# Packing the last half tiles of two feed-forward weights, and moving a head's similarity weight from the query norms to the key norms

### What does this kernel compute?

```python
# feed-forward, run after each attention; d, h = 256, 704
x1 = x @ quantize(w1).T
x2 = x @ quantize(w2).T
y = (sigmoid(x1) * x2) @ quantize(w3).T
...
# attention B; H, DK, DV = 16, 64, 128
queries, keys, values = l2norm(queries), l2norm(keys), l2norm(values)
sim = einsum('bhid,bhjd->bhij', queries, keys)
r = 1.0 / (exp(ls_iaw) + 1.0)[None, :, None, None]
attn = square(relu(1.0 - r * (1.0 - sim)))
aggr = einsum('bhij,bhjd->bhid', attn, values)
```

### What does the change do?

The last 64 columns of the second up weight are copied into the empty half of the last tile of the first, so that one group of matmuls gives both products, in the lower and the upper 64 partitions of one bank; what follows works on 64 partitions in that tile. In attention B the key sums are multiplied by the square of 1 + exp(ls_iaw) in the instruction that takes their max, and the query norms are no longer multiplied by the head's weight.

```diff
+HF = FF - (NF - 1) * P
+NUP = 2 * NF - 1
...
-        head = sb("head", [P, 4, H])
+        head = sb("head", [P, 5, H])
...
+        def rows_of(f):
+            return HF if f == NF - 1 else P
+
+        def ups(n, w):
+
+            v, f = divmod(n, NF)
+            return NUP * v + 2 * f + (w if f < NF - 1 else 0) + 1
...
-                    act.wait_ge(up_mm, 2 * n + 1)
+                    act.wait_ge(up_mm, ups(n, 0))
...
-                    act.activation(fsig[:, f % 2, 0:n_tok], bank[f % 2][:, 0:n_tok], ACT.Sigmoid).then_inc(sig_set, 1)
+                    r = rows_of(f)
+                    act.activation(fsig[0:r, f % 2, 0:n_tok], bank[f % 2][0:r, 0:n_tok], ACT.Sigmoid).then_inc(sig_set, 1)
...
             ternary(1)
             ternary(2)
+            dve.wait_ge(wq_set, 3)
+            dve.tensor_copy(w12q[:, 0, :, FF:FP], w12q[:, 1, :, (NF - 1) * P:FF].bitcast(F32)).then_inc(wq_set, 1)
             normalise(2)
...
             dve.tensor_scalar(head[:, 2, :], head[:, 1, :], -1.0, 1.0, ALU.mult, ALU.add).then_inc(r_set, 1)
+            dve.tensor_tensor(head[:, 4, :], head[:, 0, :], head[:, 0, :], ALU.mult).then_inc(r_set, 1)
...
-                    dve.wait_ge(up_mm, 2 * n + 2)
+                    dve.wait_ge(up_mm, ups(n, 1))
...
-                    dve.tensor_tensor(hid[:, f % 2, 0:n_tok], bank[2 + f % 2][:, 0:n_tok], fsig[:, f % 2, 0:n_tok], ALU.mult).then_inc(hid_set, 1)
+                    r = rows_of(f)
+                    right = bank[2 + f % 2][:, 0:n_tok] if r == P else bank[f % 2][r:2 * r, 0:n_tok]
+                    dve.tensor_tensor(hid[0:r, f % 2, 0:n_tok], right, fsig[0:r, f % 2, 0:n_tok], ALU.mult).then_inc(hid_set, 1)
...
             def queries_normalised(p):

                 dve.wait_ge(qpow_set, p + 1)
-                inv = qinv[:, :].rearrange("p (t h) -> p t h", h=2)
-                dve.tensor_tensor(inv, inv, head[:, 1:2, 2 * p:2 * p + 2].broadcast_to([P, TO, 2]), ALU.mult).then_inc(qr_set, 1)
-                dve.wait_ge(qr_set, p + 1)
...
-                dve.tensor_scalar(kvss[:, 0:8], bank[KSS_BANK][:, KSS_AT:KSS_AT + 2 * TB], NORM_EPS ** 2, None, ALU.max).then_inc(kmax_set, 1)
+                if p == 0:
+                    dve.wait_ge(r_set, 4)
+                dve.scalar_tensor_tensor(kvss[:, 0:8].rearrange("p (j h) -> p j h", h=2),
+                                         bank[KSS_BANK][:, KSS_AT:KSS_AT + 2 * TB].rearrange("p (j h) -> p j h", h=2), NORM_EPS ** 2,
+                                         head[:, 4:5, 2 * p:2 * p + 2].broadcast_to([P, TB, 2]), ALU.max, ALU.mult).then_inc(kmax_set, 1)
...
-                    for w in range(2):
+                    for w in range(2 if f < NF - 1 else 1):
...
-                                                 part[:, (f % 3) * S + t * P:(f % 3) * S + (t + 1) * P], w3q[:, f, :],
+                                                 part[0:r, (f % 3) * S + t * P:(f % 3) * S + (t + 1) * P], w3q[0:r, f, :],
...
-            pe.wait_ge(wq_set, 3)
+            pe.wait_ge(wq_set, 4)
```

More of the change, by code:

```diff
@@ L203, in program @@
             "ksq_set", "k_hi_set", "k_lo_set", "qsq_set", "v_copied", "vsq_set", "silu_set", "gate_set"))
-        (qred_set, qmax_set, qpow_set, qr_set, qn_set, qt_hi, qt_lo, q_zero) = (sem(n) for n in (
-            "qred_set", "qmax_set", "qpow_set", "qr_set", "qn_set", "qt_hi", "qt_lo", "q_zero"))
+        (qred_set, qmax_set, qpow_set, qn_set, qt_hi, qt_lo, q_zero) = (sem(n) for n in (
+            "qred_set", "qmax_set", "qpow_set", "qn_set", "qt_hi", "qt_lo", "q_zero"))
         (kmax_set, vred_set, vmax_set, kpow_set, vpow_set, bias_set, scale_set) = (sem(n) for n in (
@@ L606, in high @@
                         act.wait_ge(dn_mm, (NF - 1) * v + f - 2)
-                    act.activation(big_hi[:, (f % 3) * S:(f % 3) * S + n_tok], hid[:, f % 2, 0:n_tok], ACT.Copy).then_inc(hi_set, 1)
+                    r = rows_of(f)
+                    act.activation(big_hi[0:r, (f % 3) * S:(f % 3) * S + n_tok], hid[0:r, f % 2, 0:n_tok], ACT.Copy).then_inc(hi_set, 1)
                 for f in range(NF):
                     n = NF * v + f
-                    act.wait_ge(up_mm, 2 * n + 1)
+                    act.wait_ge(up_mm, ups(n, 0))
                     if n >= 2:
                         act.wait_ge(hid_set, n - 1)
-                    act.activation(fsig[:, f % 2, 0:n_tok], bank[f % 2][:, 0:n_tok], ACT.Sigmoid).then_inc(sig_set, 1)
+                    r = rows_of(f)
+                    act.activation(fsig[0:r, f % 2, 0:n_tok], bank[f % 2][0:r, 0:n_tok], ACT.Sigmoid).then_inc(sig_set, 1)
                     if f:
@@ L889, in low @@
                     dve.wait_ge(hi_set, n + 1)
-                    dve.tensor_tensor(big_lo[:, (f % 3) * S:(f % 3) * S + n_tok], hid[:, f % 2, 0:n_tok],
-                                      big_hi[:, (f % 3) * S:(f % 3) * S + n_tok].bitcast(F32), ALU.subtract).then_inc(lo_set, 1)
+                    r = rows_of(f)
+                    dve.tensor_tensor(big_lo[0:r, (f % 3) * S:(f % 3) * S + n_tok], hid[0:r, f % 2, 0:n_tok],
+                                      big_hi[0:r, (f % 3) * S:(f % 3) * S + n_tok].bitcast(F32), ALU.subtract).then_inc(lo_set, 1)
                 for f in range(NF):
```

### What did one profiled run look like?

One profiled execution on the slowest core, in us unless ns is written; L12 is line 12 of the kernel. 1 busy time (PEld: TensorE's weight loads), 2 busy tenths in 40 slices (PEclk: granted clock), 3 DMA queues, 4 the chain that ended last, 5 costly groups with the idle time before them and its releaser, 6 DMA issues.

```text
span 300.1 us, 4770 instructions; the slowest of 8 cores (296.7 to 300.1 us)
## 1 busy us (share of the span) xinstructions
PE 256.0 (85%) x1623; PEld 214.4 (71%) x1623; DVE 214.3 (71%) x504; ACT 155.2 (52%) x315; POOL 139.8 (47%) x132
## 2 busy tenths in 40 slices
PE   7699653999987799689899797998969989898895
PEld 5468422766655588579799696798967989897784
DVE  7957890867835859865778958869787696857544
ACT  9643201555763144225776458267582676846242
POOL 9810296000000209772868479293892938361300
PEclk9979655799999999799999799799997999999998
DMA  6968994000004301420001303004030000000001
GB/s 165 237 219 120 122 129 55 2 4 3 3 1 148 133 0 24 151 109 0 1 2 22 137 0 122 3 0 159 0 123 2 0 3 0 0 2 0 0 3 35
DMA packets 7767, 16.83 MB, mean 56 GB/s; under 512 B 1280, under 2 KB 3840, under 8 KB 7744
## 3 DMA queue, kind: packets, MB, share of 16 engines
q1 hardware_dynamic: 6960, 15.42, 19.6%
q10 hardware_dynamic: 784, 1.11, 2.9%
HBM read 13.06 MB, written 0.26 MB: 44 GB/s over the span
## 4 chain that ended last, share of the span: by engine, by line
PE 37%; DVE 25%; issue 10%; DMA 9%; POOL 8%; ACT 8%; ACTq 0%; DVEq 0%; POOLq 0%; SPq 0%
PE psum L1453 8%; PE psum L1108 6%; DMA qs<-mT 5%; PE psum L1304 4%; DMA ffn_raw<-in_w 4%; PE psum L1479 3%; DVE attn L932 3%; DVE kst L939 3%; PE psum L1208 3%; PE psum L1225 2%; ACT qs L490 2%; PE psum L1188 2%; POOL ninv L447 2%; DVE big_lo L890 2%; POOL kvinv L443 2%
## 5 line engine op out<-in xcount | busy, mean ns | idle before, releaser
L803 DVE CUSTOM_DVE_ANT_0 xn<-psum,maskrow 128x512 f32<-128x512 f32 (+1 forms) x64 | 27.4, 487 | 12.8 <-PE psum L1188 12.3
L634 ACT ACTIVATE relu<-psum,bias,scale 128x256 f32<-128x256 f32 x64 | 31.9, 569 | 6.5 <-PE psum L1440 4.8
L404 POOL TENSOR_TENSOR w_lo<-w_raw,w_hi 128x512 fp32r<-128x512 f32 (+1 forms) x24 | 29.3, 1233 | 11.8 <-DVE w_hi L872 11.8
L567 ACT ACTIVATE U<-psum 128x512 f32<-128x512 f32 (+1 forms) x48 | 22.0, 530 | 23.3 <-PE psum L1213 23.3
L1453 PE MATMUL psum<-attn,vsb 128*128 128x256 f32 x128 | 33.6, 410 | 0.0
L932 DVE TENSOR_TENSOR attn<-relu 128x512 f32<-128x512 f32 x32 | 27.6, 868 | 4.1 <-ACT relu L634 4.1
L1453 PEld LDWEIGHTS psum<-attn,vsb 128*128 128x128 f32 x128 | 25.8, 212 | 3.4
L439 POOL TENSOR_TENSOR kvinv<-kvss,expo 128x8 f32<-128x8 f32 x8 | 13.1, 1636 | 29.4 <-DVE kvss L979 29.4
L353 POOL TENSOR_TENSOR varied<-mv,eps 128x2 f32<-128x2 f32 (+1 forms) x8 | 1.7, 212 | 53.6 <-DVE mv L736 53.5
L1208 PE MATMUL psum<-qs,ks 128*128 128x512 f32 (+1 forms) x64 | 18.3, 386 | 6.8 <-DMA qs<-mT 6.7
L1188 PE MATMUL psum<-ks,qs 128*128 128x512 f32 (+1 forms) x64 | 20.3, 445 | 2.7 <-DMA ks<-U 2.1
(11 more groups left out here) (207 smaller groups left out, 781.1 us busy)
## 6 DMA issues: line engine op xcount, KB each, us to landing
w_raw<-in_wb SPq DMA_DIRECT2D x8, 896.0 KB, 4.9
ffn_raw<-in_w SPq DMA_DIRECT2D x3, 768.0 KB, 10.8
qs<-U SPq DMA_DIRECT2D x12, 128.0 KB, 9.7
ks<-U ACTq DMA_DIRECT2D x8, 128.0 KB, 9.6
qw_raw<-in_wq SPq DMA_DIRECT2D x4, 256.0 KB, 5.3
U<-in_wqk SPq DMA_DIRECT2D x2, 384.0 KB, 6.3
xres<-in_x SPq DMA_DIRECT2D x2, 256.0 KB, 3.2
ks<-U SPq DMA_DIRECT2D x4, 128.0 KB, 12.5
```

The costliest lines, as they stand in the source:

```text
L404: pool.tensor_tensor(w_lo[p % 2][:, at], w_raw[p % 2][:, at], w_hi[p % 2][:, at].bitcast(F32), ALU.subtract).then_inc(w_lo_set, 1)
L567: act.activation(PT[:, k % 2, g, 512 * j:512 * j + n], bank[P2_BANKS[j][0]][:, 0:n], ACT.Exp, scale=float(DH) ** -0.5).then_inc(p2_exp, 1)
L634: act.activation(relu[hh][:, j, :], bank[SIM_BANKS[j // 2]][:, (j % 2) * OWN:(j % 2 + 1) * OWN], ACT.Relu, bias=bias[p % 2][:, j, hh:hh + ...
L803: last = dve.tensor_tensor_reduce(masked[:, (3 * n + j) % 2, c:c + w], bank[to][:, c:c + w], maskrow[:, S - w:S], 1.0, -3.0e38, ALU.add, A ...
```

### How fast was the old version?

| what | value |
| --- | --- |
| device time, three runs | 301.22 us median (300.98 to 301.97) |
| profiled execution, span of the slowest core | 300.1 us (cores: 296.7 to 300.1 us) |
| busy of the span: PE, DVE, ACT, POOL | 256.0, 214.3, 155.2, 139.8 us |
| multiply of `qinv` by the head's weight (L954), x8 | 164 / 869 / 903 ns (least, median, most) |
| max of the keys' sums (L979), x8 | 151 / 159 / 166 ns |
| up matmuls, 512 tokens, x48 | about 390 ns each |
| up matmuls, 256 tokens, x48 | about 278 ns each |
| VectorE cast of 128x512 (L882) | 0.41 us |
| granted TensorE clock, 145 to 163, 163 to 182, 182 to 201 us | 1.00, 0.91, 0.91 of full |
| granted TensorE clock, 201 to 219, 219 to 238, 238 to 257 us | 1.00, 0.91, 1.00 of full |

### Faster or slower?

The kernel now needs 0.87% less time.

The changed kernel takes 299.3 us (median of four, 299.1 to 299.38) where the kernel before takes 301.6 us (median of four, three of which are the runs given above): ratio 0.9913, 95% interval 0.9888 to 0.9938, which is 2.6 us less (1.9 to 3.4). The profiled execution took 299.23 us, with a span of 297.1 us on its slowest core (core 4).

What follows compares the result with a forecast made beforehand. Attention B's loop over eight head pairs was taken as bound by VectorE and TensorE in turn; 301.2 - 4.1 - 1.2 - 0.1 + 0.4 = 296.2, with 0.6 us held back: 296.8 us, range 294.6 to 299.4.

Steps and rivals of the forecast that it cites:

- the main cause: Attention B: the removed multiply waits for GpSimd; without it 0.65 us less in six pairs, 0.2 us for the last, 4.1 us.
- the 0.6 us held back: Whole kernel: 0.6 us added to the summed 296.2 us for new meetings of VectorE and GpSimd.
- clock gain: Attention B: one pair with a stop of 1.7 us keeps its clock, 1.2 us less; others with long stops do not.
- What comes back: Attention B: the small norm product, both operands in SBUF, now meets GpSimd's tail, about 0.25 us.
- The feed-forward: Four matmuls fewer per pass gain 0.1 us, nothing in the first; copy costs about 0.3 us, added square about 0.1 us.

### Why was the prediction right, and where it was wrong?

The time forecast was 296.8 us with a range of 294.6 to 299.4 us, from a gain of 4.4 us; the kernel takes 299.3 us and gains 2.6 us (1.9 to 3.4). It was right on the direction and on the main cause, and counted about 2 us too much. That the time still lies in the range, 0.1 us below its upper end, owes something to luck: the 0.6 us held back was meant for new meetings of VectorE and GpSimd, but what it helped to cover was a clock gain that did not come and two costs that were too small or missing.

**The main cause, as forecast.** In each pair of heads VectorE had multiplied the query norms by the head's weight, four elements per partition, both operands in SBUF. In six of eight pairs it waited for GpSimd to end an instruction, and took 0.8 to 0.9 us where it takes 0.16 us in the others; in all six it ended within 0.03 us of the end of GpSimd's instruction. TensorE waited behind it for the normalised queries. Without it TensorE's waits there fall from 8.9 us to 3.7 us and attention B from 154.0 us to 149.6 us. A product of the same size put back at that place, result unused, brings attention B to 154.3 us when both operands lie in SBUF, and only to 149.9 us when one lies in PSUM. So it is the wait for GpSimd that had cost 4.4 us, not the work of the instruction nor its semaphore. The forecast for this was 4.1 us, and with the clock 5.3 us. The Trainium skill, page SBUF — State Buffer, section Who interferes with whom, says that a VectorE instruction with two SBUF inputs contends with a GpSimd instruction that reads SBUF, and one with at most one SBUF input does not, outside the modes that use two ports; by that rule the two forms should differ as they do (0.90 against 0.16 us), and the traces agree.

**What comes back, as forecast.** The small norm product behind the query product was said to meet the end of GpSimd's instruction, for 0.25 us. In the pair read for the forecast it went from 0.15 us to 0.30 us, and in five of eight pairs it now takes 0.27 to 0.30 us; so about 0.15 us comes back in each of these, and the gain of that part was sized a little low.

**The clock, wrong.** The step was: one pair, whose stop of 1.7 us gets shorter, keeps its full clock, worth 1.2 us. The pair did keep it on the slowest cores, where its eight aggregation matmuls, at about 171 us, went from 2.26 us to 1.73 us. But the halved clock (1.2 of 2.4 GHz) didn't go, it moved: the stretches of attention B at half clock add up to 12.4 us before and 12.4 us after, as means of eight cores (10.7 to 13.7 us in the other kernels). Granted clock by stretch of the changed kernel, busy times of core 4 (its clock is the number after the engines):

```profile
145.00:163.00 18.00, 17.75 (x119) 16.87 (x120) 13.51 (x27) 13.07 (x28) 13.53 (x12) 0.91 0.01 1
163.00:182.00 19.00, 18.53 (x131) 17.10 (x130) 15.46 (x33) 13.32 (x29) 13.50 (x13) 1.00 0.18 63
182.00:201.00 19.00, 17.26 (x103) 15.61 (x102) 13.70 (x27) 9.92 (x22) 12.86 (x11) 0.82 0.15 50
```

On the slowest core before, these three were 1.00, 0.91 and 0.91: the middle one is won, the two beside it are lost. The pair had also been read on the slowest core alone: before, only three of the eight cores had a stretch at half clock near 168 us, and the other five had one near 143 us instead. By these sums the term of 1.2 us was worth nothing.

**The feed-forward, too small a cost.** The step was that the four matmuls saved per pass bring 0.1 us, and that the copy and the added square cost 0.4 us. The copy costs 0.27 us and the square nothing that shows; the last pass, from which the 0.1 us was to come, takes 0.08 us more. In the first pass the up products do end earlier, with the last one starting 13.3 us after the first instead of 14.2 us, but from there to the start of the last addition of rows it takes 9.2 us instead of 8.1 us: VectorE, busy with casts and low parts, sets that end. Before, on TensorE with 512 tokens:

```profile
122.47 0.38 PE L1315 MATMUL psum<-w3q,big_hi 128*128 128x256 f32 x1 [2.23 <-DVE big_lo L890]
...
124.16 0.39 PE L1315 MATMUL psum<-w3q,big_hi 128*128 128x256 f32 x1 [0.48 <-DVE big_lo L890]
```

After:

```profile
123.67 0.39 PE L1335 MATMUL psum<-w3q,big_hi 128*128 128x256 f32 x1 [2.63 <-DVE big_lo L906]
...
125.36 0.58 PE L1335 MATMUL psum<-w3q,big_hi 64*128 64x256 f32 x1 [0.47 <-DVE big_lo L906]
```

TensorE waits 0.4 us longer for the same low part. The last down matmuls run at half clock in both kernels (0.41 us each where 0.28 us is usual), but it lasts longer: in every kernel with the feed-forward part the halved clock from there on lasts 6.8 us, in every kernel without it 3.4 us. Whether the longer stop or the matmuls that now use 64 rows lengthen it was not separated. With the feed-forward part alone the kernel was 1.1 us slower (0.5 to 1.7), of which its trace places 0.5 us; the remainder stays open.

**The placement, not seen at all.** The diff makes a tile of constants 64 bytes longer, and with it all tiles behind it move. With this alone (an unused row in the kernel before) the kernel took 304.2 us against 302.7 us, ratio 1.0047 (1.0023 to 1.0071), which is 1.4 us. About 0.7 us of it sits in attention A, where the packets of 2048 bytes take 223.5 ns instead of 217.0 ns and the first masked scores come about 0.7 us later after the maxima (10.42 us instead of 9.69 us). By the traces the mean core needs 0.9 us more up to the ternary weights; what the slowest core loses beyond that has no place. The Trainium skill, page DMA: Bandwidth & Descriptors, section How a descriptor splits into AXI transactions, says that a transfer not begun at a multiple of 256 bytes also fetches the bytes from that multiple on, in beats of 32. As an estimate from that page, a packet of 2048 bytes that begins up to 160 bytes past such a multiple takes 64 to 69 beats, and one that begins 64 bytes further on takes two more, 2.9 to 3.1%; the packets took 3.0% more. But no trace gives the addresses, and from a start that lies 192 or 224 bytes past a multiple the same shift would save beats. Only these two placements were run, so the agreement is no proof of the rule, and why the packets take longer stays open.

As a sum over the parts: 4.4 us from attention B, less 0.27 us for the copy, 0.3 to 0.8 us for the rest of the feed-forward part and 0.7 to 1.4 us for the placement, leaves 1.9 to 3.1 us, which holds the measured 2.6 us.

### What carries over to other kernels?

An instruction of VectorE that takes five times its usual time and ends when GpSimd's instruction ends is waiting, not working: look at its least and most duration, and at whether both operands lie in SBUF. Fold it into one that reads PSUM anyway, as was done here, or take one operand from PSUM, as the stand-in product did. When a tile changes its size, compare the stretches that the diff doesn't touch: a new row allocated last left the other tiles where they were, and the stretch took 9.88 us instead of 10.68 us. Matmuls saved in a stretch that another engine ends brought nothing here, and TensorE's clock was halved for 6.8 us instead of 3.4 us after them.

### What did the runs show of the hardware?

- 64 bytes of placement made the DMA packets of 2048 bytes within SBUF 3% longer in the mean (217.0 to 223.5 ns), and the kernel 0.47% slower.
- A product of 128x4 on VectorE took 0.16 us with one operand in PSUM in all eight pairs, in six of them beside a GpSimd instruction, and 0.88 us in the median with both in SBUF.
- A down matmul with 64 rows took 0.28 us at full clock, as long as one with 128 rows; half a tile in the contraction saved no time. The last pass of the changed kernel shows both:

```profile
293.07 0.28 PE L1335 MATMUL psum<-w3q,big_lo 128*128 128x256 f32 x1
293.19 0.28 PE L1335 MATMUL psum<-w3q,big_hi 128*128 128x256 f32 x1
...
293.74 0.28 PE L1335 MATMUL psum<-w3q,big_lo 64*128 64x256 f32 x1
293.85 0.28 PE L1335 MATMUL psum<-w3q,big_hi 64*128 64x256 f32 x1
```
